# Relation sums as one pass over split values, in a fused graph layer and expert layer

## What was changed

From the fifth group on (`NARROW = 4`), the values are split: ScalarE rounds them to an fp32r high part, GpSimd subtracts for the low part, both side by side in `vals_parts`. TensorE then makes one product per graph of `loop_edges` (now fp32r) with both parts, 256 columns wide, into both side banks. VectorE adds the two halves, and the residual reads the sum. The first four groups keep the old product. Of the products of zeros the first eight stay, the other 18 are gone. The orders of all engines are new.

```diff
+NARROW = 4
+def narrow(g):
+    return g < NARROW
...
-        loop_edges = sb("loop_edges", [P, 2, TOK])
+        loop_edges = sb("loop_edges", [P, 2, TOK], F32R)
+        vals_parts = sb("vals_parts", [P, GB, 2, P], F32R)
...
+            def values_low(g):                                   # GpSimd
+                if gnn and live(g.k) and not narrow(g.k):
+                    pool.wait_ge(s_vals_hi, g.c + 1 - NARROW)
+                    nc.gpsimd.tensor_tensor(vals_parts[:, :, 1], vals[:, :, :], vals_parts[:, :, 0].bitcast(F32),
+                                            ALU.subtract).then_inc(s_vals_lo, 1)
...
+            def values_high(g):                                  # ScalarE
+                if gnn and live(g.k) and not narrow(g.k):
+                    act.wait_ge(s_vals, g.c + 1)
+                    act.wait_ge(s_agg, g.c)
+                    nc.scalar.activation(vals_parts[:, :, 0], vals[:, :, :], ACT.Copy).then_inc(s_vals_hi, 1)
...
             def values(g):                                       # VectorE
                     dve.wait_ge(s_gate, g.c + 1)
-                    wait(dve, s_agg, g.c)
+                    if narrow(g.k - 1):
+                        wait(dve, s_agg, g.c)
+                    else:
+                        dve.wait_ge(s_vals_lo, g.c - NARROW)
...
+            def sum_halves(g):                                   # VectorE
+                if gnn and live(g.k) and not narrow(g.k):
+                    dve.wait_ge(s_agg, g.c + 1)
+                    v.tensor_tensor(ps_hg[:, :, 0:P], ps_hg[:, :, 0:P], ps_hg[:, :, P:2 * P], ALU.add)\
+                        .then_inc(s_sum, 1)
+
             def residual1(g):                                    # VectorE
...
+                        dve.wait_ge(s_sum, g.c + 1 - NARROW)
+                        v.scalar_tensor_tensor(tok3(X_of(g.k)), ps_hg[:, :, 0:P], 0.0, tok3(X_of(g.k)),
+                                               ALU.max, ALU.add).then_inc(s_x1, 1)
...
-            def sum_edges(g):
+            def sum_edges(g, *uses):                             # TensorE
                     pe.wait_ge(s_edges, g.c + 1)
                     pe.wait_ge(s_vals, g.c + 1)
+                    if not narrow(g.k):
+                        bank_free(*uses)
+                        pe.wait_ge(s_vals_lo, g.c + 1 - NARROW)
                     for b in range(GB):
                         o = slice(b * P, (b + 1) * P)
-                        last = t.matmul(ps_a[:, o], loop_edges[:, g.buf, o], vals[:, b], start=True, stop=True)
+                        if narrow(g.k):
+                            last = t.matmul(ps_a[:, o], loop_edges[:, g.buf, o].bitcast(F32), vals[:, b],
+                                            start=True, stop=True)
+                        else:
+                            last = t.matmul(ps_hg[:, b], loop_edges[:, g.buf, o],
+                                            vals_parts[:, b].rearrange("p n d -> p (n d)"), start=True, stop=True)
                     last.then_inc(s_agg, 1)
```

TensorE's start, and its repeated order after it (the other engines' orders are changed in the same manner):

```diff
                 idle_products(pe, 8)
                 pe_turn_loop(pe)
-                idle_products(pe, 5)
                 pe_gate(pe)
-                idle_products(pe, 1)
                 pe_centre_hg(pe)
-                idle_products(pe, 1)
                 transpose_norm1(G[0])
                 pe_centre_first(pe, 0)
+                pe_centre_first(pe, 1)
                 pe_centre_router(pe)
-                idle_products(pe, 2)
+                pe_centre_first(pe, 2)
                 gate_products(G[0])
-                idle_products(pe, 4)
+                pe_centre_first(pe, 3)
                 sum_edges(G[0])
...
             def iteration(i, n, parity):
+                third_layer(at(-2), 3)
+                second_layer(at(-1), 1)
+                third_layer(at(-2), 4)
                 first_layer(at(0), 0)
-                second_layer(at(-1), 1)
+                first_layer(at(0), 1)
...
-                gate_products(at(2), ("router", at(1)), ("low2", at(1)), ("residual2", at(-3)), ("values", at(1)),
-                              ("router", at(0)))
+                sum_edges(at(2), ("router", at(1)), ("values", at(2)), ("low2", at(1)), ("residual2", at(-3)),
+                          ("residual1", at(1)), ("router", at(0)))
                 first_layer(at(0), 4)
                 logits(at(1))
                 third_layer(at(-1), 2)
-                sum_edges(at(2))
-                third_layer(at(-1), 3)
-                transpose_output(at(-2), ("values", at(2)), ("router", at(1)), ("low2", at(1)), ("residual2", at(-3)),
-                                 ("values", at(1)), ("router", at(0)))
+                transpose_norm1(at(3))
+                first_layer(at(0), 5)
+                transpose_output(at(-2), ("residual1", at(2)), ("router", at(1)), ("values", at(2)), ("low2", at(1)),
+                                 ("residual2", at(-3)), ("residual1", at(1)), ("router", at(0)))
                 second_layer(at(0), 0)
-                first_layer(at(0), 5)
-                third_layer(at(-1), 4)
```

More of the change, by code:

```diff
@@ new lines, in act_pipeline @@
+                first_relu(G[8], 2)
+                values_high(G[10])
+                first_relu(G[8], 3)
+                router_relu(G[9])
+                router_relu_all(G[9])
+                weighted_high(G[7], 3)
+                normalise1(G[11])
+                weighted_high(G[7], 4)
+                first_relu(G[8], 4)
+                sum_over(G[13])
+                norm1_high(G[11])
+                exponentials(G[9])
+                weighted_high(G[7], 5)
+                first_relu(G[8], 5)
@@ new lines, in act_pipeline @@
+                normalise2(G[10])
+                weighted_high(G[8], 0)
+                norm2_high(G[10])
+                first_relu(G[9], 0)
+                first_relu(G[9], 1)
+                weighted_high(G[8], 1)
+                copy_output(G[7])
+                gap_tanh(G[9])
+                gate_tanh(G[11])
+                weighted_high(G[8], 2)
+                first_relu(G[9], 2)
+                values_high(G[11])
+                first_relu(G[9], 3)
+                router_relu(G[10])
@@ new lines, in act_pipeline @@
+                router_relu_all(G[10])
+                weighted_high(G[8], 3)
+                normalise1(G[12])
+                weighted_high(G[8], 4)
+                first_relu(G[9], 4)
+                sum_over(G[14])
+                norm1_high(G[12])
+                exponentials(G[10])
+                weighted_high(G[8], 5)
+                first_relu(G[9], 5)
+                normalise2(G[11])
+                weighted_high(G[9], 0)
+                norm2_high(G[11])
+                first_relu(G[10], 0)
@@ L1500, in iteration @@
                 at = frame(i, n, parity)
-                add_eps1(at(3))
+                first_low(at(0), 1)
+                route(at(0), "diff")
+                weigh(at(-1), 2)
+                route(at(0), "tilt", "both")
                 statistics1(at(4), 1)
+                route(at(0), "w")
+                values(at(2))
+                route(at(0), "hi")
+                statistics1(at(4), 0)
+                route(at(0), "whole", "lo")
+                aggregate1(at(4))
+                turn_weights(at(0))
@@ new lines, in dve_pipeline @@
+                aggregate1(G[4])
+                route(G[0], "rank1", "best1")
+                values(G[2])
+                route(G[0], "first")
+                collect_over(G[4])
+                route(G[0], "rest")
+                first_low(G[0], 3)
+                route(G[0], "e2", "sum")
+                add_eps1(G[4])
+                route(G[0], "hit2", "rsum", "rank2", "gap", "best2")
+                residual1(G[2])
+                route(G[0], "second")
+                statistics2(G[2], 1)
@@ L1595, in dve_pipeline @@
+                route(G[0], "diff")
                 norm2_low(G[1])
-                route(G[0], "first", "rest", "e2", "hit2", "sum", "rank2", "best2", "rsum", "gap", "second", "diff",
-                      "both", "tilt", "w", "hi", "whole", "lo")
+                route(G[0], "tilt", "both", "w", "hi", "whole", "lo")
                 turn_weights(G[0])
-                first_low(G[0], 2)
-                statistics1(G[4], 1)
-                values(G[2])
-                route(G[1], "z")
-                first_low(G[0], 3)
@@ L1614, in dve_pipeline @@
-                norm1_low(G[3])
+                route(G[1], "z", "sum_z", "max", "shifted", "rank1", "best1", "first", "rest")
+                values(G[3])
+                route(G[1], "e2")
+                collect_over(G[5])
+                route(G[1], "sum", "hit2")
+                first_low(G[1], 0)
+                route(G[1], "rsum", "rank2", "gap", "best2")
                 weigh(G[0], 0)
                 weigh(G[0], 1)
-                route(G[1], "rank1")
-                first_low(G[1], 0)
@@ L1667, in dve_pipeline @@
```

(188 more changed lines are left out.)

1196 lines of the change are left out of this document (562 added, 634 removed).

## The program it belongs to

```python
h = layernorm(x) @ W_loop.T;  g = h @ Wg_loop.T
vals = (h + b_loop) * sigmoid(g + bg_loop)
x = x + relu(einsum((adj_t == 1), vals))        # the relation sum; relations 2..40 do not occur in this input
rh = relu(layernorm(x) @ router_w1 + b1);  top 2 of 6 experts, softmax weights w
h1 = relu(layernorm(x) @ expert_w1[e] + b1[e]);  h2 = relu(h1 @ expert_w2[e] + b2[e])
x = x + sum over the two chosen e of w[e] * (h2 @ expert_w3[e] + b3[e])
```

## Where the time went without the edit

| what | value |
|---|---|
| time, median of 3 runs | 322.21 us (320.91 to 323.6) |
| the profiled execution: time / span | 320.83 us / 319.0 us |
| busy: PE / PEld / DVE | 302.3 / 244.3 / 271.5 us |
| busy: ACT / POOL | 229.5 / 219.8 us |
| chain that ended last | PE 62%, DMA 7%, issue 5%, DVE 4% |
| relation sums, L2116 | 17.1 us busy, 128 passes |
| products of zeros, L2007 | 8.3 us busy, 24 recorded |

### Profiler output for the unedited kernel

How to read it: one execution, slowest core, us unless ns; L and a number is a source line. 1 busy time by engine, 2 the same in 40 slices (tenths; PEclk the granted TensorE clock), 3 DMA queues, 4 the chain that set the end, 5 groups by cost and what they waited for, 6 DMA issues and landing times.

```text
span 319.0 us, 6449 instructions
## 1 busy us (share of the span) xinstructions
PE 302.3 (95%) x1578; PEld 244.3 (77%) x1580; DVE 271.5 (85%) x983; ACT 229.5 (72%) x484; POOL 219.8 (69%) x261
## 2 busy tenths in 40 slices
PE   7989788999999999999999999999999999989993
PEld 3667557878688888888888888888888888776781
DVE  4677899997899999989899999999999798787763
ACT  1757876877787878696878878777877875664551
POOL 6644887686687777777688867797578677464660
PEclk9999999999999999999999999999999999999997
DMA  7910372415343352617253364427060611507512
GB/s 211 219 43 4 105 202 69 158 55 206 101 160 129 107 189 76 233 41 257 53 202 102 83 217 120 166 75 269 6 236 7 204 34 65 179 17 229 205 35 75
DMA packets 43706, 41.02 MB, mean 129 GB/s; under 512 B 10073, under 2 KB 37229, under 8 KB 43662
## 3 DMA queue, kind: packets, MB, share of 16 engines
q1 hardware_dynamic: 43076, 40.33, 39.9%
q10 hardware_dynamic: 586, 0.20, 0.3%
HBM read 35.54 MB, written 4.98 MB: 127 GB/s over the span
## 4 chain that ended last, share of the span: by engine, by line
PE 62%; DMA 7%; issue 5%; DVE 4%; SPq 2%; ACT 1%; POOL 1%; DVEq 0%; ACTq 0%
PE ps_l L2062 16%; PE ps_l L2065 15%; PE ps_l L2063 15%; DMA wb<-w_mem 5%; PE ps_side L2069 5%; PE ps_side L2116 3%; DMA w_mem<-w_turned 2%; PE ps_side L2106 1%; PE ps_side L2105 1%; PE ps_side L2104 1%; PE ps_route L2146 1%; SPq L436 1%; PE ps_l L2181 1%; PE ps_side L2062 1%; PE ps_side L2063 1%
## 5 line engine op out<-in xcount | busy, mean ns | idle before, releaser
L706 POOL TENSOR_TENSOR r_lo<-v,r_hi 128x512 fp32r<-128x512 f32 x94 | 121.0, 1293 | 36.4 <-ACT r_hi L956 36.2
L2062 PE MATMUL ps_l<-r_hi,w_hi 128*128 128x512 f32 x192 | 80.8, 421 | 2.3 <-DVE v L1486 2.2
L1486 DVE SCALAR_TENSOR_TENSOR v<-ps_l,minus_bias,wb 128x512 f32<-128x512 f32 x96 | 70.8, 739 | 10.1 <-issue 4.7
L2065 PE MATMUL ps_l<-r_lo,w_hi 128*128 128x512 f32 x192 | 75.6, 394 | 0.0
L2063 PE MATMUL ps_l<-r_hi,w_lo 128*128 128x512 f32 x192 | 75.5, 393 | 0.0
L948 ACT ACTIVATE r_hi<-ps_l 128x512 fp32r<-128x512 f32 x96 | 56.9, 596 | 25.6 <-PE ps_l L2065 24.4
L956 ACT ACTIVATE r_hi<-v 128x512 fp32r<-128x512 f32 x96 | 60.1, 627 | 17.3 <-DVE v L1486 14.5
L1476 DVE SCALAR_TENSOR_TENSOR r_lo<-ps_l,r_hi 128x512 fp32r<-128x512 f32 x96 | 65.1, 680 | 5.1 <-ACT r_hi L948 3.9
L874 ACT ACTIVATE xn<-X,shift,rstd 128x128 f32<-128x128 f32 x120 | 49.2, 481 | 0.6 <-POOL shift L673 0.3
L2062 PEld LDWEIGHTS ps_l<-r_hi,w_hi 128*128 128x128 f32 x192 | 36.2, 189 | 10.3 <-issue 4.8
L2065 PEld LDWEIGHTS ps_l<-r_lo,w_hi 128*128 128x128 f32 x192 | 36.0, 188 | 8.4
(11 more groups left out here) (137 smaller groups left out, 534.5 us busy)
## 6 DMA issues: line engine op xcount, KB each, us to landing
wb<-w_mem SPq DMA_DIRECT2D x48, 512.0 KB, 5.0
X<-in_x_dram SPq DMA_DIRECT2D x16, 256.0 KB, 3.3
adj_in<-in_adj_dram SPq DMA_DIRECT2D x16, 256.0 KB, 2.9
out_dram<-X SPq DMA_DIRECT2D x15, 256.0 KB, 2.5
raw_all<-in_L_ffn_expert_w_dram SPq DMA_DIRECT2D x3, 384.0 KB, 6.2
w_mem<-w_turned SPq DMA_DIRECT2D x64, 12.0 KB
w_rows<-w_mem SPq DMA_DIRECT2D x16, 36.0 KB
out_dram<-out_last SPq DMA_DIRECT2D x1, 256.0 KB, 2.9
```

The source lines that it names most:

```text
L706: nc.gpsimd.tensor_tensor(r2_lo[:, r], v2[:, e % 2], r2_hi[:, r].bitcast(F32), ALU.subtract)\
L1486: v.scalar_tensor_tensor(v2[:, e % 2], ps_l2[e % 2][:, :], minus_bias2[:, e:e + 1], wb[:, buf, e], ALU.max, ALU.mult).then_inc(s_v2[e], 1)
L2062: t.matmul(ps_, w_hi_, x_hi, start=start, stop=False)
L2065: return t.matmul(ps_, w_hi_, x_lo, start=False, stop=stop)
```

## Forecast, written ahead of the run

TensorE was taken to set the time in mid-run, busy 40 of 40 us at clock 1.00. From 322.2 us, less 5.2 saved, plus 2 given back, came 319.0 us, range 314.5 to 324.0.

## Timing with the edit

Run time went up by 0.94%.

| kernel | time, median | ratio to the kernel before |
|---|---|---|
| before | 320.62 us (319.67 to 323.6, 20 runs) | 1 |
| changed | 324.63 us (321.16 to 327.12, 20 runs) | 1.0094, 95% interval 1.0069 to 1.0119 |

The changed kernel is 0.94% slower. Its profiled execution took 325.94 us with a span of 324.2 us (before: 320.83 and 319.0).

A forecast was written before the change was run, and what follows sets the result against it.

The forecast's parts named there:

- That saves 0.43 us in each of 12 groups, 5.2 us in all.: Relation sum on TensorE, from the fifth group: four one-pass products take 0.47 us instead of 0.90, saving 5.2 us.
- They sat mostly in waits, so I count nothing for them: Start of the run: removing 18 of the 26 products of zeros was counted as no gain and no loss.
- The new orders may move start and end by a microsecond or two either way.: Start and end of the run: the new engine orders shift the time by 1 or 2 us, direction open.
- Its sums for VectorE: Repeated groups: VectorE's load rises from 15.9 to 16.6 us per group, while TensorE's falls from 17.1 to 16.65.
- I expect 2 us of the 5.2 to be given back.: Repeated groups: waits between VectorE and TensorE, and the output transpose kept waiting by filled side banks, return 2 us.
- the worry that the two would not mesh: Repeated groups: TensorE and VectorE, both full and in fixed order, will hardly run without waits; 2 us expected lost.
- The strongest way to the other side ... the path from values to relation sum grows.: 12 groups: longer paths around relation sum cost TensorE 0.9 us each, 10.8 us, time 327.8 us; over 1% slower 0.17.

## Review

### Why the prediction was wrong

The forecast was 319.0 us, 1% below the 322.2 us it started from; the measured time is 324.63 us, 0.94% slower than before (0.69 to 1.19%). The main cause is the removal of 18 products of zeros at the start, which the prediction priced at nothing: TensorE's clock then fell to half for about 20 us, and putting them back took the changed kernel from 324.63 to 318.81 us. The gain that was forecast could not come, since the new relation sum never ran. Step by step:

- **"That saves 0.43 us in each of 12 groups, 5.2 us in all."** This never ran. The new test on the group is hidden by a local helper of the same name, whose result always counts as true, so every group keeps the old fp32 sum: 128 passes before and after, 0.81 us to the next product in both, and not one instruction on the split values. The price itself was right: with the helper renamed, and so the one-pass sum really made, it took 0.47 us. What failed was the step before the sum: that the new branch runs from the fifth group on. Of the forecast, 3.2 us of net gain (5.2 less 2) fall away with it.
- **"They sat mostly in waits, so I count nothing for them"**, of the 18 products of zeros. This is the main cause of the slowdown. The products do sit in waits, and just there they kept TensorE's clock up. Without them TensorE has waits of 0.39, 0.67 and 0.34 us between 5 and 8.5 us; its granted clock falls from 1.00 to 0.50 at about 9.3 us and comes back at about 29.7 us, and the 256-column products between start 0.21 us apart instead of 0.12. Put back into the changed kernel, they brought it from 324.63 to 318.81 us (0.9875 of the kernel before, 0.9801 to 0.9949). Taken out of the kernel before and nothing else changed, they brought it to 329.26 us (1.0243, 1.0204 to 1.0281). So they are worth 2.2% in the new orders (1.0094 / 0.9875; 1.5 to 3.0% by the interval of 0.9875) and 2.4% in the old, 7 to 8 us by the ratios (5.8 us between the two medians in the new orders). That the clock is the way, in the profiled executions, is shown by another kernel, the changed one with only the first seven put back: where its clock stayed at 1.00, TensorE was busy for 298.1 us instead of 308.0, and that is the whole difference of the spans (314.5 and 324.2 us). The Trainium skill, "TensorE: Matmul & The Clock Gate", section "What's actually happening", says that the throttled clock is the default and that activity releases it; by that rule idle filling can be worth more than it costs, and the two runs, with the products put back and taken out, agree.
- **"The new orders may move start and end by a microsecond or two either way."** The direction was left open and the size was small: with all the filling in place the new orders alone gain 1.25% (0.5 to 2.0%), 4 us at the middle, on three executions. The two profiled spans differ by 2.4 us, 319.0 against 316.6, and TensorE's busy time is 302.3 us in both, so it is all in its waits (16.7 and 14.3 us). None of it lies in the repeated part, where a group takes 17.48 us before and 17.45 us after. It comes in the start and the drain: the fifth relation sum starts 1.1 us earlier (72.63 instead of 73.70 us) and the last one 2.2 us (266.44 instead of 268.66). These times also correct a reading of the prediction, which took 17.1 us for a group from seven operations in 120 us; starts four groups apart, 110.65 and 180.58 us, give 17.48. Its sums for VectorE then come to 17.0 us a group with one operation more (37.34 of 40 us is 16.3, plus 0.68) and TensorE's to 17.05, just as close to each other as it had them.
- **"I expect 2 us of the 5.2 to be given back."** In the kernel as changed there was nothing to give back. With the one-pass sum really made and the products of zeros in place, more than all was given back: TensorE's sum fell by 0.43 us, yet the group rose from 17.45 to 17.79 us and the time by 4.6 us, from 318.81 to 323.37 us. VectorE was busy for 39.08 of 40 us and TensorE for 39.01, and in the group that was read the wait for the residual cost TensorE 0.65 us. So the worry that the two would not mesh was right in kind. That kernel has two VectorE operations more per group, not the one counted (the low half is copied out of PSUM first), so it does not size the forecast's 2 us; moving that copy to ScalarE made it 346.4 us, with waits of its own, and does not size it either.
- **"The strongest way to the other side ... the path from values to relation sum grows."** The changed kernel was slower, but not by this way: the path did not change. The prediction listed the removal of the products and priced it at zero, without asking what they do when TensorE would otherwise stand.

A sum from independent terms, as ratios: 0.9875 for the new orders, times 1.0243 for the products of zeros as measured in the old orders, is 1.0115, within the measured 1.0069 to 1.0119.

One thing does not fit. Four of the twenty executions of the changed kernel show mean clocks of 0.988 to 0.999 and still took 324.88 to 327.12 us, while those at 0.971 and 0.972 took 321.16 to 321.96. So the loss is shown for the products of zeros, and in the profiled executions for the clock; that every execution lost its time by a fall of the clock is not shown.

### What to carry to other kernels

An instruction that computes nothing and sits in a wait was not free to remove here (2.2 and 2.4% in two orders of the kernel), since TensorE's clock fell without it: price the stretch behind it at both clock levels, and look at the waits that stay. Before a new branch is priced, make sure that it can be reached, here by looking for its name in the enclosing scope; afterwards, count the instructions per engine and look for the new tile in the trace, since equal counts settle it in a minute. And where two engines are nearly full (40.0 and 37.3 of 40 us here), work taken from the first and given to the second may bring nothing: 0.43 us taken from TensorE per group and two operations of 0.7 us given to VectorE made the group 0.34 us longer.

### What the runs showed of the hardware

- At the start the clock fell behind short waits, not one long one. In the changed kernel 1.4 us of waits in three pieces (the longest 0.67 us) between 5 and 8.5 us were followed by half clock from 9.3 to 29.7 us, although TensorE was busy for 9.65 of the 10 us from 10 to 20 us. In the kernel before, 0.26 us of waits in the same place were not followed by a fall. Later waits did not decide alone: with the first seven products of zeros put back, in the profiled execution TensorE was busy for only 7.33 of the 10 us from 10 to 20 us and stood for 2.8 us at 61 to 64 us, and its clock stayed at 1.00; in the changed kernel it fell within the same stand, of 2.7 us, and was half until 77 us.
- Near that edge the outcome varies between executions of one program: with only the first seven products of zeros put back, two executions kept a mean clock of 0.994 and 0.996 (317.27 and 316.26 us) and two had 0.966 (324.33 and 324.41 us). The fastest two are like the fastest with all eighteen (316.02 us at 0.996).
- The granted clock in the records is not to be trusted at the very start. It reads 1.00 there, but in the kernel before the first eight 512-column products of zeros take 3.53 us (0.44 each), and the five of the same form at 4.91 us take 1.24 us (0.25 each). The Trainium skill, "TensorE: Matmul & The Clock Gate", section "Seeing it yourself", warns that trace events of the clock gate can be unreliable; the trace agrees with it here. This bears on the four executions of the changed kernel that took 324.88 to 327.12 us at mean clocks of 0.988 to 0.999. Whether their start ran at half clock without a record of it, or they lost the time otherwise, was not tested.
